# Rows' sums of the second graph layer as a 130th column of the projection, and another order in the graph layers

## The edit

The weights of the second layer get a 130th column, so that e2 comes out of the same product as the values. ScalarE copies it with them. Then four transposes, each of that one column read 128 times with stride zero, put e2 on all partitions of `psR`. They come behind `project` on TensorE and wait for the copy. The fourth layer keeps its product, but behind the projection instead of ahead of it. In both layers ScalarE's order changes (the third and fourth leaky slopes come earlier, the copy stands ahead of all exponentials), and VectorE negates the peaks ahead of the negatives of the ELU instead of behind the reciprocals.

```diff
--- before.py
+++ after.py
@@ -653,13 +653,14 @@
     DEEP = 3
     KEEP = 3 if last_layer else 5
     BANKS = 2 if last_layer else 1
+    WIDE = DIM + 1 if last_layer else DIM + 2
     k = Build(nc, ctx, "gat3" if last_layer else "gat1", c["arena"])
     k.at(64 if last_layer else 143.25)
     xn = k.sb("xn", [P, 2, ROW])
     hT = k.sb("hT", [P, NODES])
     if last_layer:
         k.at(72)
-    wh = k.sb("wh", [P, KEEP, TILES, DIM + 1])
+    wh = k.sb("wh", [P, KEEP, TILES, WIDE])
     k.at(80 if last_layer else 0)
     away = k.sb("away", [P, 2, TILES * NODES], BF16)
     score = k.sb("score", [P, TILES, NODES])
@@ -845,6 +846,8 @@
             if b0:
                 dve.wait_ge(ahead["x_updated"], b0.n + 1)
                 norm.moments_of(nc, dve, x_tiles(X, b0), b0)
+            if b2:
+                negated(b2.n)
             if last:
                 negatives(last.n)
             if b3:
@@ -853,8 +856,6 @@
                 norm.aggregates(nc, dve, b0)
             if turn:
                 evacuate(turn.n, 1)
-            if b2:
-                negated(b2.n)
             if b1:
                 mask(b1)
             if last:
@@ -914,7 +915,7 @@
                 act.wait_ge(ahead["adjT_psum"], 4 * BATCH)
             act.wait_ge(s["hT_psum"], n + 1)
             if n >= 1:
-                act.wait_ge(s["wh_psum"], n)
+                act.wait_ge(s["erow_psum" if last_layer else "wh_psum"], n)
             nc.scalar.activation(hT[:], psE[:], ACT.Relu).then_inc(s["hT_ready"], 1)
 
         def copy_values(n):
@@ -923,7 +924,7 @@
             act.wait_ge(s["wh_psum"], n + 1)
             if n >= KEEP:
                 act.wait_ge(s["prob_ready" if last_layer else "pv_done"], (4 if last_layer else 1) * (n - KEEP + 1))
-            nc.scalar.activation(wh[:, n % KEEP, :, :], psW[:, :, 0:DIM + 1], ACT.Copy
+            nc.scalar.activation(wh[:, n % KEEP, :, :], psW[:, :, 0:WIDE], ACT.Copy
                                  ).then_inc(s["wh_ready"], 1)
 
         def step(found):
@@ -935,6 +936,8 @@
                 rises(b2.n, 1)
             if b2:
                 peaks(b2.n)
+            if b2:
+                rises(b2.n, 2)
             if turn:
                 evacuate(turn.n, 0)
             if b1:
@@ -942,19 +945,17 @@
             if last:
                 exp_of_negatives(last.n)
             if b2:
-                rises(b2.n, 2)
-            if b2:
-                exponentials(b2.n, 0)
-            if b2:
                 rises(b2.n, 3)
-            if b2:
-                exponentials(b2.n, 1)
-            if b2:
-                exponentials(b2.n, 2)
             if turn:
                 evacuate(turn.n, 2)
             if b1:
                 copy_values(b1.n)
+            if b2:
+                exponentials(b2.n, 0)
+            if b2:
+                exponentials(b2.n, 1)
+            if b2:
+                exponentials(b2.n, 2)
             if b2:
                 exponentials(b2.n, 3)
         return lambda t, stages=None: step(found_at(t, LAGS, stages))
@@ -987,24 +988,33 @@
 
         def project(n):
             pe.wait_ge(s["hT_ready"], n + 1)
-            if n >= 2:
-                pe.wait_ge(s["score_ready"], 4 * (n - 1))
-            elif n == 1 and not last_layer:
-                pe.wait_ge(ahead["probT_act"], 12 * BATCH)
-                pe.wait_ge(ahead["probT_dve"], 4 * BATCH)
-            elif n == 0 and last_layer:
+            if n == 0 and last_layer:
                 pe.wait_ge(ahead["score_taken"], 32 * BATCH)
                 pe.wait_ge(ahead["adjT_ready"], 4 * BATCH)
-            elif last_layer:
-                pe.wait_ge(ahead["score_taken"], 32 * BATCH)
-            nc.tensor.matmul(psR[n % 2][:], w["u_row"][:], hT[:], start=True, stop=True
-                             ).then_inc(s["erow_psum"], 1)
             if n >= 1:
                 pe.wait_ge(s["wh_ready"], n)
             for t in range(TILES):
-                last = nc.tensor.matmul(psW[:, t, 0:DIM + 1], hT[:, t * P:(t + 1) * P], w["W_u"][:],
+                last = nc.tensor.matmul(psW[:, t, 0:WIDE], hT[:, t * P:(t + 1) * P], w["W_u"][:],
                                         start=True, stop=True)
             last.then_inc(s["wh_psum"], 1)
+
+        def sums_of_rows(n):
+            pe.wait_ge(s["hT_ready" if last_layer else "wh_ready"], n + 1)
+            if n >= 2:
+                pe.wait_ge(s["score_ready"], 4 * (n - 1))
+            elif last_layer:
+                pe.wait_ge(ahead["score_taken"], 32 * BATCH)
+            elif n == 1:
+                pe.wait_ge(ahead["probT_act"], 12 * BATCH)
+                pe.wait_ge(ahead["probT_dve"], 4 * BATCH)
+            if last_layer:
+                nc.tensor.matmul(psR[n % 2][:], w["u_row"][:], hT[:], start=True, stop=True
+                                 ).then_inc(s["erow_psum"], 1)
+                return
+            for t in range(TILES):
+                last = nc.tensor.transpose(psR[n % 2][:, t * P:(t + 1) * P],
+                                           wh[:, n % KEEP, t, DIM + 1:DIM + 2].broadcast_to([P, P]), c["ident"])
+            last.then_inc(s["erow_psum"], 1)
 
         def weighed(n):
             if n >= BANKS:
@@ -1037,6 +1047,8 @@
                 transpose_probs(turn.n)
             if b1:
                 project(b1.n)
+            if b1:
+                sums_of_rows(b1.n)
             if weigh:
                 weighed(weigh.n)
         return lambda t, stages=None: step(found_at(t, LAGS, stages))
@@ -1455,9 +1467,8 @@
               "wqT": k.sb("wqT", [P, DIM]), "bqs": k.sb("bqs", [P, 1])}
         w1, w2, w3 = {}, {"a": parts["a2"]}, {}
         for name, w in (("u1", w1), ("u3", w3)):
-            w["u"] = k.sb(name, [P, 2])
-            w["u_row"] = k.sb(f"{name}_row", [P, P])
-            w["W_u"] = k.sb(f"{name}_W_u", [P, DIM + 1])
+            w["W_u"] = k.sb(f"{name}_W_u", [P, DIM + (2 if name == "u1" else 1)])
+        w3["u"], w3["u_row"] = k.sb("u3", [P, 1]), k.sb("u3_row", [P, P])
         c["arena"] = -(-nc.sbuf_base // 64) * 64
         k.arena = c["arena"]
         k.at(0)
@@ -1512,17 +1523,15 @@
             nc.vector.tensor_scalar(w0["wqT"][:], once["wqT"], scale, None, ALU.mult).then_inc(weights_ready, 1)
             nc.vector.tensor_scalar(w0["bqs"][:], once["bq"], scale, None, ALU.mult).then_inc(weights_ready, 1)
             steps[0](1)
-            nc.vector.memset(ones[:], 1.0).then_inc(weights_ready, 1)
             dve.wait_ge(u_psum, 2)
-            nc.vector.tensor_copy(w1["u"][:], psU[:, 0:2]).then_inc(weights_ready, 1)
-            nc.vector.tensor_copy(w3["u"][:], psU[:, 2:4]).then_inc(weights_ready, 1)
             nc.vector.tensor_copy(w1["W_u"][:, 0:DIM], once["w1"]).then_inc(weights_ready, 1)
             nc.vector.tensor_copy(w3["W_u"][:, 0:DIM], once["w3"]).then_inc(weights_ready, 1)
-            nc.vector.tensor_copy(w1["W_u"][:, DIM:DIM + 1], psU[:, 0:1]).then_inc(weights_ready, 1)
+            nc.vector.tensor_copy(w1["W_u"][:, DIM:DIM + 2], psU[:, 0:2]).then_inc(weights_ready, 1)
             nc.vector.tensor_copy(w3["W_u"][:, DIM:DIM + 1], psU[:, 3:4]).then_inc(weights_ready, 1)
-            dve.wait_ge(weights_ready, 9)
-            nc.vector.tensor_scalar(w1["u_row"][:], ones[:], w1["u"][:, 1:2], None, ALU.mult).then_inc(weights_ready, 1)
-            nc.vector.tensor_scalar(w3["u_row"][:], ones[:], w3["u"][:, 0:1], None, ALU.mult).then_inc(weights_ready, 1)
+            nc.vector.memset(ones[:], 1.0).then_inc(weights_ready, 1)
+            nc.vector.tensor_copy(w3["u"][:], psU[:, 2:3]).then_inc(weights_ready, 1)
+            dve.wait_ge(weights_ready, 8)
+            nc.vector.tensor_scalar(w3["u_row"][:], ones[:], w3["u"][:], None, ALU.mult).then_inc(weights_ready, 1)
             for number, *at in steps_in_order("dve")[2:]:
                 steps[number](*at)
 
@@ -1541,7 +1550,7 @@
             steps = [layer.programs[4](pe) for layer in layers]
             steps[0](0)
             steps[0](1)
-            pe.wait_ge(weights_ready, 11)
+            pe.wait_ge(weights_ready, 9)
             for number, *at in steps_in_order("pe")[2:]:
                 steps[number](*at)
```

More of the change, by code:

```diff
@@ L944, in step @@
             if b2:
-                rises(b2.n, 2)
+                rises(b2.n, 3)
+            if turn:
+                evacuate(turn.n, 2)
+            if b1:
+                copy_values(b1.n)
             if b2:
                 exponentials(b2.n, 0)
-            if b2:
-                rises(b2.n, 3)
             if b2:
@@ L953, in step @@
                 exponentials(b2.n, 2)
[L954 to L957, removed]
             if b2:
```

## The program it belongs to

```python
Wh = einsum('bni,io->bno', h, W)
e1 = Wh @ a1                      # one number for each row
e2 = Wh @ a2                      # one number for each column
e = e1[:, :, None] + e2[:, None, :]
e = where(e > 0, e, 0.2 * e)
attention = softmax(where(adj > 0, e, -9e15), axis=2)
x = x + elu(einsum('bnm,bmo->bno', attention, Wh))
```

## Where the time went without the edit

| what | value |
|---|---|
| median of 3 runs | 948.71 us |
| the profiled execution | 947.84 us, its span 946.0 us |
| TensorE busy | 849.9 us, 90% |
| VectorE busy | 793.8 us, 84% |
| ScalarE busy | 789.3 us, 83% |
| GpSimd busy | 638.1 us, 67% |
| mean granted TensorE clock | 0.975 |

### One profiled run, no edit

How to read it: one execution, slowest core, us unless ns; L and a number is a source line. 1 busy time by engine, 2 the same in 40 slices (tenths; PEclk the granted TensorE clock), 3 DMA queues, 4 the chain that set the end, 5 groups by cost and what they waited for, 6 DMA issues and landing times.

```text
span 946.0 us, 20886 instructions
## 1 busy us (share of the span) xinstructions
PE 849.9 (90%) x6084; PEld 669.7 (71%) x6084; DVE 793.8 (84%) x2477; ACT 789.3 (83%) x1749; POOL 638.1 (67%) x1012
## 2 busy tenths in 40 slices
PE   3799999999999988489999789999999999868886
PEld 1567666776676766368887678788787887657776
DVE  2678888888888888569998389999999999968994
ACT  1789999999999987679999678888888877599995
POOL 3125555555555545999998958878778786459995
PEclk9999999999999999689999999999999999979999
DMA  9787788888888661253442313131131310001112
GB/s 167 102 112 108 101 113 114 119 114 113 113 114 112 91 89 24 25 75 58 68 59 32 45 23 46 23 45 24 25 45 23 45 24 1 1 1 35 46 36 67
DMA packets 56896, 61.01 MB, mean 64 GB/s; under 512 B 3024, under 2 KB 44112, under 8 KB 56784
## 3 DMA queue, kind: packets, MB, share of 16 engines
q1 hardware_dynamic: 31440, 34.52, 25.2%
q0 software_dynamic: 25344, 25.17, 18.7%
HBM read 55.48 MB, written 4.19 MB: 63 GB/s over the span
## 4 chain that ended last, share of the span: by engine, by line
PE 70%; ACT 12%; issue 8%; DVE 4%; POOL 3%; DMA 2%; SPq 0%; ACTq 0%; POOLq 0%; DVEq 0%
PE gat_psO L1027 10%; PE att_psT L526 9%; PE kinds_psO L1337 6%; PE att_psS L511 6%; PE kinds_psS L1309 6%; PE kinds_psS L1311 5%; PE kinds_psS L1310 5%; PE att_psO L542 5%; PE gat_psT L984 3%; ACT att_prob L437 3%; PE gat_psR L1000 2%; PE gat_psW L1005 2%; ACT gat_leaky L875 2%; PE att_psW L628 2%; PE att_psW L588 2%
## 5 line engine op out<-in xcount | busy, mean ns | idle before, releaser
L437 ACT ACTIVATE att_prob<-att_score,att_low 128x512 f32<-128x512 f32 x256 | 182.6, 715 | 25.7 <-DVE att_low L318 25.7
L1161 DVE COPY_PREDICATED kinds_chosen<-kinds_is_kind,kinds_psS 128x256 f32<-128x256 uint16 x512 | 176.2, 440 | 6.7 <-PE kinds_psS L1311 3.5
L318 DVE CUSTOM_DVE_ANT_0 att_score<-att_psS,att_away 128x512 f32<-128x512 f32 x256 | 165.4, 680 | 17.7 <-PE att_psS L511 12.8
L526 PEld LDWEIGHTS att_psT<-all_kept,att_prob 128*128 128x128 f32 x1024 | 116.0, 142 | 54.5 <-issue 35.2
L526 PE MATMUL att_psT<-all_kept,att_prob 128*128 128x128 f32 x1024 | 148.6, 278 | 4.9 <-ACT att_probT L446 4.1
L446 ACT ACTIVATE att_probT<-att_psT 128x512 f32<-128x512 f32 x192 | 111.2, 589 | 11.9 <-PE att_psT L526 9.7
L1309 PE MATMUL kinds_psS<-kinds_hhi,kinds_ahi 128*128 128x512 f32 x256 | 102.5, 401 | 6.1 <-issue 6.1
L511 PE MATMUL att_psS<-att_ks,att_qs 96*128 96x512 f32 x256 | 96.5, 457 | 11.4 <-DMA att_ks<-att_klo 7.7
L1311 PE MATMUL kinds_psS<-kinds_hhi,kinds_alo 128*128 128x512 f32 x256 | 100.0, 391 | 0.0
L1310 PE MATMUL kinds_psS<-kinds_hlo,kinds_ahi 128*128 128x512 f32 x256 | 99.8, 390 | 0.0
L114 POOL TENSOR_SCALAR att_norm_var<-att_norm_mv 128x4 f32<-128x4 f32 x16 | 3.1, 194 | 139.1 <-DVE att_norm_mv L103 139.1
(11 more groups left out here) (133 smaller groups left out, 2148.2 us busy)
## 6 DMA issues: line engine op xcount, KB each, us to landing
all_adj<-in_adj POOLq DMA_DIRECT2D x48, 512.0 KB, 5.7
att_qs<-att_qhi SPq DMA_DIRECT2D x32, 256.0 KB, 5.0
att_ks<-att_khi SPq DMA_DIRECT2D x32, 256.0 KB, 7.3
all_x<-in_x SPq DMA_DIRECT2D x16, 256.0 KB, 9.2
att_qs<-att_qlo SPq DMA_DIRECT2D x16, 256.0 KB, 7.0
att_ks<-att_klo SPq DMA_DIRECT2D x16, 256.0 KB, 8.7
out<-all_x SPq DMA_DIRECT2D x16, 256.0 KB, 2.3
all_first<-in_first SPq DMA_DIRECT2D x1, 322.5 KB, 3.5
```

The lines of the kernel that those rows point to most:

```text
L318: nc.vector.tensor_tensor_reduce(score[:, hd, :], psS[:, hd, :], away[:, b.par, nt * NODES:(nt + 1) * NODES], 1.0, FAR, ALU.add, ALU.min, ...
L437: nc.scalar.activation(prob[:, g % 2, hd, :], score[:, hd, :], ACT.Exp, bias=low[:, g % 2, hd:hd + 1], scale=-1.0, accum_out=total[:, b.pa ...
L526: last = nc.tensor.transpose(psT[:, hd % 2, mt, :], prob[:, g % 2, hd, mt * P:(mt + 1) * P], c["ident"])
L1161: nc.vector.copy_predicated(chosen[:, t % 2, halves[i]], is_kind[:, kind - 1, cols[i]], psS[kind - 1][:, halves[i]]).then_inc(s["score_tak ...
```

## Timing with the edit

New time over old: 1.0292, so slower.

| | before | after |
|---|---|---|
| median | 947.96 us (943.85 to 950.63, 6 runs) | 974.43 us (972.22 to 976.77, 6 runs) |
| ratio | 1 | 1.0292 (1.0267 to 1.0317) |
| span of the profiled execution | 946.0 us | 970.8 us |

What follows compares the result with a forecast made beforehand. The prediction took GpSimd's 8.77 us a batch as the second layer's floor. It added 3.0 us (0.2 us for each of 15 batches), most likely 0 in the fourth layer, to 948.7 us: 951.7 us, range 945.0 to 959.0 us.

Steps and rivals of the forecast that it cites:

- TensorE's round: Second layer: 1.37 us in place of 1.02 us on TensorE, 0.35 us more; 0.2 us lost for each of 15 batches.
- GpSimd sets the pace of the second layer, 8.77 us is a floor: Second layer: residual updates start 8.77 us apart and GpSimd gets no less work, so saved TensorE work helps only at the ends.
- the room in TensorE's round: Second layer: 0.43 us of TensorE waiting for GpSimd's scaling, in the transposes of the probabilities; not all of it free.
- The sums cost TensorE 0.35 us more in a round: Second layer: four transposes 0.60 us, copy 0.57 us and handovers 0.2 us in place of the 1.02 us product.
- two handovers: Second layer, TensorE's wait for ScalarE's copy between projection and transposes: 0.2 us on top of the copy, as an estimate.
- ScalarE, nearly full, must reach the copy on time: Second layer: a condition on using TensorE's room, as TensorE waits for ScalarE's copy of the values, 0.57 us.
- The fourth layer: 0 to 3 us, most likely 0: Fourth layer keeps its work; the negation's wait, now ahead of the negatives, can reach ScalarE, costing 0 to 3 us.
- The 0.59 us at which the negation was seen: Fourth layer before the change: negating the peaks, 512 elements, took 0.59 us while GpSimd updated.
- ScalarE's fuller order may save 1.7 us at the borders: Borders of the layers: about 1.7 us saved, with an early copy and all 0.35 us absorbed, giving 947.0 us.

## Review

### Why the prediction was wrong

The forecast was 951.7 us, slightly slower, in a range of 945 to 959 us; the kernel took 974.43 us. Its direction was right and its size was not. What it priced in the second layer was TensorE's round; what cost most of the time was two small VectorE instructions that waited for GpSimd.

**The main cause.** Two small VectorE instructions, 512 elements each, came to wait for GpSimd's residual update, with other engines' inputs behind them in VectorE's order. In the fourth layer it is the negation of the peaks (the maxima that the exponentials subtract), moved ahead of the negatives of the ELU: 1.28 us, against 0.53 to 0.95 us in the kernel before, where the negatives and the aggregates did not stand behind it. With its input in PSUM it took 0.16 us, the period fell from 7.80 to 7.09 us and the kernel from 974.4 to 968.0 us. In the second layer it is the summits (each row's largest score plus its e1), whose place in VectorE's order did not change: the change moved them in time to just ahead of the update, they took 1.64 us instead of 0.17 us, and GpSimd itself then waited 1.14 us a batch for the layer norm's aggregates behind them. With the negation already put back (967.6 us), the maxima in PSUM brought the period from 9.55 to 8.63 us and the kernel to 958.7 us. With the moments and aggregates ahead of the summits instead, which still ended with the update, the period was 8.63 to 8.89 us and the kernel took 962.3 us; so the cost runs through what stands behind the waiting instruction. Together the removal of both waits took 15.7 us of 26.5 us away. The Trainium skill, page "SBUF — State Buffer", section "Who interferes with whom", says that a VectorE instruction with two SBUF inputs (against one of GpSimd that reads SBUF), or in a two-port mode, contends with GpSimd for a shared port, and that one with at most one SBUF input outside those modes does not; by that rule the summits and the negation should wait and should stop waiting with an operand in PSUM, and both did (1.64 to 0.16 us, 1.28 to 0.16 us).

**"GpSimd sets the pace of the second layer, 8.77 us is a floor."** Right but for 0.14 us: with the summits' wait gone the period was 8.63 us, and GpSimd waited for no other engine. The failing step was what the forecast built on it, that other engines' delays count only as far as they use up the room in TensorE's round. GpSimd can be made to wait by VectorE, and it was: 1.14 us a batch, in a stretch where it had waited for no other engine before the change. The period rose by 0.88 us, where 0.2 us was forecast.

**"The sums cost TensorE 0.35 us more in a round: a wait for the copy, four transposes, less the product."** Well sized: the wait measured 0.69 us (0.77 us forecast) and the transposes 0.65 us (0.60 us), 0.32 us more than the product's 1.02 us. The 0.2 us in it for two handovers came from no row; the wait was 0.09 us longer than the copy's 0.60 us. But TensorE was not where it counted. The sums also start the scores, for which VectorE now stood 1.25 us a batch, and the summits follow the scores. In that kernel they were issued 0.34 us ahead of the update, where they had been 3.2 us ahead. The forecast followed the saved and added work on TensorE and never put the scores and what follows them on a time axis beside GpSimd's update.

**"ScalarE, nearly full, must reach the copy on time."** It was early, not late: with the copy ahead of all exponentials ScalarE stood 0.64 us a batch for the projection. With ScalarE's old order instead, TensorE waited up to 3.4 us for the copy and the kernel took 1007.1 us; with both new orders but the sums as before, ScalarE waited up to 3.5 us for the projection and it took 984.5 us. Both also had stretches of lower granted clock (0.76 of full speed from 500 to 520 us in the first, 0.50 from 891.8 to 893.8 us in the other, where the projection took 1.93 us in place of 1.05 us, as it did in six batches of the fourth layer), which is part of their times. Of the combinations run, the new sums did better with the new order, and the new order with the projection first.

**"The fourth layer: 0 to 3 us, most likely 0."** The mechanism was named and its size missed: it measured 12.8 us from first to sixteenth batch. The 0.59 us at which the negation was seen were the rest of an update of 1.27 us that had begun 0.71 us earlier; the full update, 1.26 us, was not taken as the price. And loops pay it in each batch: negation, negatives, ScalarE's exponential of them (0.84 us of waiting), the other exponentials, the next peaks; or negation, negatives, aggregates, GpSimd (1.06 us of waiting), the next update. What is left with the negation put back is 7.08 us instead of 6.85 us, which is the sum of a loop through ScalarE's new order, read from the timeline of that kernel: rectified rows to projection 0.62 us, projection to copy 1.20 us, copy 0.50 us, four exponentials 2.82 us, two slopes 1.22 us, peaks 0.10 us, third slope 0.61 us.

**"ScalarE's fuller order may save 1.7 us at the borders."** Not seen: with the wait of the negation and that of the summits gone the kernel still took 958.7 us. Of the rest, some 11 us to the kernel before, the spans put 5.6 us in the fourth layer (2.6 us of it the settled period), 2.0 us in the second and 4.4 us ahead of it. These parts, and whether the 130th column is worth having under another order, were not tried one by one.

**The first layer, which the forecast put at nothing.** Its steps are unchanged, yet every kernel with the 130th column ended it later, by 1.9 to 5.3 us against the two kernels that kept the old sums, one execution each. Its residual updates came every 21.83 to 21.90 us in the six and every 21.64 to 21.65 us in the two. The cause stays open.

### What to carry to other kernels

Before a small VectorE instruction is moved, or anything is made later that it depends on, look at what GpSimd is doing at its new time. Here an addition of two SBUF operands (1.64 us) and a scaling within SBUF (1.28 us), 512 elements each, lasted until GpSimd's instruction ended, and held back everything behind them in VectorE's order; with one operand in PSUM both took 0.16 us, without any change of order. And the engine that seems to set the pace is a bound only while nothing that it needs stands behind its own work in another engine's order: follow each producer of its inputs once around the period. A duration seen once during another engine's work can be the rest of a wait, as the negation's 0.59 us were, and is then not its price at another time.

### What the runs showed of the hardware

- A waiting VectorE instruction was passed over between two GpSimd instructions. The summits were issued at 461.68 us, 0.34 us ahead of the update, while GpSimd scaled its last tile, and ended only with the update, 1.64 us later. In the fourth layer with the negation put back, issued during GpSimd's four shorter scalings (1.41 us together), a summit took 0.31 to 0.35 us. The Trainium skill, page "SBUF — State Buffer", section "Summary: rules for kernel authors", has the second to issue wait until the first finishes; in the second layer it waited through the next one too, and the measurement decides.
- Transposing one column read 128 times with stride zero cost 273 ns an instruction in the median, as much as the transposes of the normalised rows and of the probabilities (273 ns each).
- Moving the maxima into PSUM lengthened the read-out behind each score from 0.08 to 0.14 us, and a score's pitch from 0.61 to 0.65 us; GpSimd, which set the period there, did not wait for it.
